# Seeding the residual into PSUM from ScalarE, and dividing the evictions between VectorE and ScalarE

**Trace summary.** The page is one execution under the profiler, slowest core; times in us unless marked ns, Lnnn a source line. Parts: engine busy times, 40 slices in busy tenths (PEclk is TensorE's granted clock), DMA queues, the critical chain, the costliest instruction groups (busy, mean ns, idle before and its releaser), DMA issues.

```text
span 1665.4 us, 16993 instructions
## 1 busy us (share of the span) xinstructions
PE 1556.7 (93%) x4448; PEld 508.2 (31%) x4448; DVE 1600.0 (96%) x966; ACT 1001.4 (60%) x1322; POOL 387.4 (23%) x423
## 2 busy tenths in 40 slices
PE   0499999999999999999999999999999999999998
PEld 0133323333333333333333333333333333333322
DVE  5799999999999999999999999999999999999996
ACT  4476674748657476674747657475674648667311
POOL 0303114232221312114231221322114230231320
PEclk9999999999999999999999999999999999999999
DMA  9667778878777777868868777777878868777334
GB/s 315 206 222 259 265 241 274 273 236 274 260 250 273 261 256 255 272 238 274 274 236 275 258 253 272 258 261 252 269 243 273 273 238 275 255 262 267 127 114 151
DMA packets 84046, 415.93 MB, mean 250 GB/s; under 512 B 9920, under 2 KB 10304, under 8 KB 59456
## 3 DMA queue, kind: packets, MB, share of 16 engines
q1 hardware_dynamic: 84032, 415.77, 74.5%
HBM read 214.40 MB, written 201.33 MB: 250 GB/s over the span
## 4 chain that ended last, share of the span: by engine, by line
PE 40%; DVE 31%; issue 19%; ACT 5%; DMA 2%; DVEq 1%; SPq 1%; POOL 1%; ACTq 0%; POOLq 0%
DVE z L481 10%; DVE q L468 7%; PE m L607 7%; DVE ring L500 7%; PE m L609 7%; PE m L592 6%; PE m L594 6%; DVE z L490 6%; PE m L608 6%; PE m L593 5%; ACT unused L328 3%; DMA ring<-x_dram 2%; ACT q L375 1%; DVEq L468 1%; PE small L578 0%
## 5 line engine op out<-in xcount | busy, mean ns | idle before, releaser
L328 ACT ACTIVATE unused<-ring 128x2048 uint8 (+1 forms) x372 | 708.6, 1905 | 67.5 <-DMA ring<-x_dram 46.5
L481 DVE TENSOR_TENSOR z<-q 128x2048 f32<-128x2048 f32 (+1 forms) x256 | 437.5, 1749 | 27.3 <-POOL q L285 27.0
L490 DVE SCALAR_TENSOR_TENSOR z<-ring,z 128x2048 f32<-128x2048 f32 (+1 forms) x256 | 437.2, 1747 | 0.0
L468 DVE TENSOR_TENSOR q<-ring 128x2032 f32 (+3 forms) x256 | 433.9, 1735 | 0.0
L284 POOL TENSOR_TENSOR q<-ring,mean 128x24 f32<-128x24 f32 (+1 forms) x128 | 192.4, 1503 | 950.2 <-ACT q L375 945.3
L383 ACT ACTIVATE ring<-m,bias 128x512 f32 (+1 forms) x256 | 173.9, 683 | 252.5 <-PE m L610 252.1
L592 PE MATMUL m<-z,wts 128*128 128x512 f32 x512 | 287.3, 643 | 22.9 <-DVE ring L500 22.5
L500 DVE SCALAR_TENSOR_TENSOR ring<-m,bias,ring 128x2048 f32 (+1 forms) x128 | 299.7, 2341 | 8.9 <-PE m L595 8.9
L607 PE MATMUL m<-z,wts 128*128 128x512 f32 x512 | 290.0, 648 | 0.0
L594 PE MATMUL m<-z,wts 64*128 64x512 f32 x512 | 287.6, 641 | 0.0
L595 PE MATMUL m<-z,wts 64*128 64x512 f32 x512 | 287.5, 641 | 0.0
(11 more groups left out here) (63 smaller groups left out, 590.2 us busy)
## 6 DMA issues: line engine op xcount, KB each, us to landing
out_dram<-ring SPq DMA_DIRECT2D x128, 1024.0 KB, 4.6
ring<-x_dram SPq DMA_DIRECT2D x32, 2176.0 KB, 8.6
out_dram<-ring SPq DMA_DIRECT2D x256, 256.0 KB, 4.8
ring<-x_dram SPq DMA_DIRECT2D x96, 544.0 KB, 10.3
ring<-x_dram SPq DMA_DIRECT2D x32, 1088.0 KB, 5.0
ring<-x_dram SPq DMA_DIRECT2D x16, 1152.0 KB, 7.8
ring<-x_dram SPq DMA_DIRECT2D x16, 1024.0 KB, 7.4
ring<-x_dram SPq DMA_DIRECT2D x16, 576.0 KB, 11.5
```

The source lines that it names most:

```text
L328: act.activation(unused[:, :], slot(img, k, RING * kind)[:, t, 1:1 + SLOT_ROWS, :].rearrange("p r c -> p (r c)"), ACT.Square if kind else ...
L468: dve.tensor_tensor(q[:, t, 1:SUB_ROWS + 1, 1:W], x9[:, t, 0:SUB_ROWS, 1:W], x9[:, t, 1:SUB_ROWS + 1, 0:W - 1], ALU.add).then_inc(ready, 1)
L481: dve.tensor_tensor(zs[:, t, :, :], q[:, t, 0:SUB_ROWS, 0:W], q[:, t, 1:SUB_ROWS + 1, 1:QW], ALU.add).then_inc(ready, 1)
L490: op = dve.scalar_tensor_tensor(out=zs, in0=here[:, t, :], scalar=5.0, in1=zs, op0=ALU.mult, op1=ALU.subtract)
```

**Starting point.**

- time, median of 3 runs: 1667.95 us (1667.69 to 1669.01)
- profiled execution: span 1665.4 us, 16993 instructions
- PE busy: 1556.7 us, 93% (the identity multiplication, line 608: 265.7 us)
- DVE busy: 1600.0 us, 96%
- ACT busy: 1001.4 us, 60%
- POOL busy: 387.4 us, 23%
- DMA: 250 GB/s over the span, 74.5% of 16 engines
- chain that ended last: PE 40%, DVE 31%, issue 19%, ACT 5%

**Reference program.**

```python
def _gn(v, G=32, eps=1e-5):
    g = v.reshape(B_, G, C_ // G, H_, W_)
    m = jnp.mean(g, axis=(2, 3, 4), keepdims=True)
    s = jnp.var(g, axis=(2, 3, 4), keepdims=True)
    return ((g - m) / jnp.sqrt(s + eps)).reshape(v.shape)

def _L0_conv_ref(x, merge_w, merge_b):
    lap = jnp.array([[0.0, -1.0, 0.0], [-1.0, 4.0, -1.0], [0.0, -1.0, 0.0]], dtype=x.dtype)
    edges = conv(x, lap per channel, padding=((1, 1), (1, 1)))
    out = x + edges
    y = conv 1x1(out, merge_w)            # 192 x 192 channels
    return y + merge_b[None, :, None, None]

x = x + _L0_conv_ref(_gn(x), L0_conv_merge_w, L0_conv_merge_b)
```

**Modification.** There is one PSUM tensor m of two tiles (h = 0, 1), each with the streams A top, A bottom and B. Before TensorE accumulates, ScalarE copies x into PSUM: in tile 0 for B (512 elements, seed_0), in tile 1 for all three streams (1536 elements, seed_1). The identity multiplication is gone. VectorE evicts A of tile 0 alone (bias and x added); ScalarE evicts B of tile 0, and A and B of tile 1. TensorE takes tile 1's multiplications in the reverse order of tile 0's. ScalarE's statistics are 16 units for an image, of 4096 elements (A) and 2048 (B) in turn, given to sub-tiles 0 to 5. The small chain for variance and reciprocal deviation moves from GpSimd to VectorE; GpSimd does both side columns of q in one instruction; the row above an image half is kept in a tensor of its own, top_row, and a slot has 17 rows in place of 18. wts and bias have two buffers. Stores of a sub-tile go after both evictions. The program is written out for all 16 images, without the hardware loops.

```diff
-        m1 = pb("m1", [P, 2, 2, TILE])
-        m2 = pb("m2", [P, 2, TILE])
+        m = pb("m", [P, 2, STREAMS, TILE])
...
+            def store(n, s):
+                g = n * SUBS + s
+                src = rows(n, s, 0, SUB_ROWS)
                 a, b = s * SUB, (s + 1) * SUB
-                sp.dma_start(out_half[img, 0:CA, :, a:b],
+                sp.wait_ge(a0_evacuated, g + 1)
+                sp.wait_ge(h1_evacuated, g + 1)
+                sp.dma_start(out_half[n, 0:CA, :, a:b],
...
+                first = ((n * STEPS + k) % RING) * SLOT + (s * SUB_ROWS) % SLOT_ROWS * W
+                left_right = bass.AP(ring, first, [[RING * SLOT, P], [STREAM, STREAMS], [W, SUB_ROWS], [2 * W - 1, 2]])
+                q_left_right = bass.AP(q, QW, [[STREAMS * QROWS * QW, P], [QROWS * QW, STREAMS], [QW, SUB_ROWS], [W, 2]])
+                pads = bass.AP(mean, 0, [[STREAMS, P], [1, STREAMS], [0, SUB_ROWS], [0, 2]])
...
+            def statistic(n, k, kind, part):
+                number = STATS * n + k * 4 + kind * 2 + part if n else k * 2 + part
+                act.wait_ge(loaded[k], landed(n, k))
+                if n and k == 0 and kind == 0 and part == 0:
+                    act.wait_ge(sums_ready, n)
+                wait_past(act, partial_ready, number - (STATS // 2 if n else 0))
+                planes = slot(n, k)[:, 2 * part:2 + part, 0:SLOT_ROWS, :].rearrange("p t r c -> p t (r c)")
+                size = (2 - part) * SLOT_ROWS * W
+                act.activation(unused[:, 0:size].rearrange("p (t f) -> p t f", t=2 - part), planes,
+                               ACT.Square if kind else ACT.Identity,
+                               accum_out=partials[:, kind, part, k:k + 1]).then_inc(partial_ready, 1)
...
+            def carry(n, s):
+                act.wait_ge(s_b_ready, n * SUBS + s + 1)
                 act.activation(q[:, :, 0, :], q[:, :, SUB_ROWS, :], ACT.Identity).then_inc(q_carried, 1)
-            def evacuate(img, s, h):
-                act.wait_ge(m2_ready[h], img * SUBS + s + 1)
-                if s == 0 and h == 0:
-                    act.wait_ge(bias_ready, img + 1)
-                dst = rows(img, s, h * TILE_ROWS, TILE_ROWS)[:, 2, :, :].rearrange("p r c -> p (r c)")
-                act.activation(dst, m2[:, h, :], ACT.Identity, bias=bias[:, 1:2]).then_inc(m2_evacuated[h], 1)
+            def seed_0(n, s):
+                if s == 0:
+                    act.wait_ge(loaded[0], landed(n, 0))
+                wait_past(act, b0_evacuated, n * SUBS + s)
+                act.activation(m[:, 0, 2, :], tile_rows(n, s, 0)[:, 2, :], ACT.Identity).then_inc(seeded[0], 1)
+            def seed_1(n, s):
+                wait_past(act, h1_evacuated, n * SUBS + s)
+                act.activation(m[:, 1, :, :], tile_rows(n, s, 1), ACT.Identity).then_inc(seeded[1], 1)
+            def evacuate_0(n, s):
+                act.wait_ge(b0_summed, n * SUBS + s + 1)
+                if s == 0:
+                    act.wait_ge(bias_ready, n + 1)
+                act.activation(tile_rows(n, s, 0)[:, 2, :], m[:, 0, 2, :], ACT.Identity,
+                               bias=bias[:, n % 2, 1:2]).then_inc(b0_evacuated, 1)
+            def evacuate_1(n, s):
+                act.wait_ge(h1_summed, n * SUBS + s + 1)
+                here = tile_rows(n, s, 1)
+                act.activation(here[:, 0:2, :], m[:, 1, 0:2, :], ACT.Identity, bias=bias[:, n % 2, 0:1])
+                act.activation(here[:, 2, :], m[:, 1, 2, :], ACT.Identity,
+                               bias=bias[:, n % 2, 1:2]).then_inc(h1_evacuated, 1)
+            summed_at = ((0, 1), (2, 3), (4, 5, 6), (7, 8), (9, 10, 11), (12, 13, 14, 15), (), ())
+            def next_statistics(n, s, second):
+                units = summed_at[s]
+                half = (len(units) + 1) // 2
+                for unit in units[half:] if second else units[:half]:
+                    k, kind, part = unit // 4, unit // 2 % 2, unit % 2
+                    statistic(n + 1, k, kind, part)
...
+            for n in range(B):
+                more = n + 1 < B
                 for s in range(SUBS):
+                    following = (n, s + 1) if s + 1 < SUBS else (n + 1, 0)
+                    if more and s == SUBS - 1:
+                        means_and_pads(n + 1)
+                        bottom_pads(n + 1)
+                        deviation(n + 1)
+                    if more:
+                        next_statistics(n, s, False)
+                    evacuate_0(n, s)
+                    if following[0] < B:
+                        seed_0(*following)
+                        if following[1] < SUBS - 1:
+                            carry(*following)
+                    if more:
+                        next_statistics(n, s, True)
+                        if s == SUBS - 1:
+                            scale_weights(n + 1)
+                    evacuate_1(n, s)
+                    if following[0] < B:
+                        seed_1(*following)
...
+            def evacuate_a0(n, s):
+                dve.wait_ge(a0_summed, n * SUBS + s + 1)
+                if s == 0:
+                    dve.wait_ge(bias_ready, n + 1)
+                dst = tile_rows(n, s, 0)[:, 0:2, :]
+                dve.scalar_tensor_tensor(out=dst, in0=m[:, 0, 0:2, :], scalar=bias[:, n % 2, 0:1], in1=dst,
+                                         op0=ALU.add, op1=ALU.add).then_inc(a0_evacuated, 1)
+
...
                 for s in range(SUBS):
+                    if s + 1 < SUBS:
+                        neighbours(n, s + 1)
                         if s == 0:
+                            total_bias(n)
+                        neighbour_sum(n, s + 1)
+                        evacuate_a0(n, s)
+                        stencil(n, s + 1)
+                        if s == SUBS - 2 and n + 1 < B:
+                            sum_partials(n + 1)
+                    elif n + 1 < B:
+                        neighbours(n + 1, 0)
+                        variance(n + 1)
+                        top_neighbours(n + 1)
+                        neighbour_sum(n + 1, 0)
+                        evacuate_a0(n, s)
+                        reciprocal_deviation(n + 1)
+                        stencil(n + 1, 0)
                     else:
+                        evacuate_a0(n, s)
...
+            def whole(n, g, h, seed_a):
+                zt = z[:, g % 2, :, h * TILE:(h + 1) * TILE]
+                w = wts[:, n % 2, :]
+                for t in range(2):
+                    pe.matmul(m[:, h, t, :], w[:, 0:CA], zt[:, t, :], start=not seed_a, stop=seed_a,
+                              skip_group_check=True)
+                return pe.matmul(m[:, h, 2, :], w[:, WTS_A + WTS_BA:WTS], zt[:, 2, :], start=False, stop=True,
+                                 skip_group_check=True)
+            def half_rows(n, g, h):
+                zt = z[:, g % 2, :, h * TILE:(h + 1) * TILE]
+                w_ba = wts[:, n % 2, WTS_A:WTS_A + WTS_BA]
+                pe.matmul(m[:, h, 0, :], w_ba[0:CB, :], zt[0:CB, 2, :], start=False, stop=True, skip_group_check=True)
+                return pe.matmul(m[:, h, 1, :], w_ba[CB:P, :], zt[CB:P, 2, :], start=False, stop=True,
+                                 skip_group_check=True)
+            def half_columns(n, g, h):
+                zt = z[:, g % 2, :, h * TILE:(h + 1) * TILE]
+                w_ab = wts[:, n % 2, CA:C]
+                pe.matmul(m[0:CB, h, 2, :], w_ab, zt[:, 0, :], start=False, stop=True, skip_group_check=True)
+                return pe.matmul(m[CB:P, h, 2, :], w_ab, zt[:, 1, :], start=False, stop=True, skip_group_check=True)
+            set_bits()
+            group_averages(0)
+            for n in range(B):
                 for s in range(SUBS):
+                    g = n * SUBS + s
                     if s == 0:
+                        mean_through_weights(n)
+                        pe.wait_ge(weights_ready, n + 1)
+                    pe.wait_ge(z_ready, g + 1)
+                    pe.wait_ge(seeded[0], g + 1)
+                    wait_past(pe, a0_evacuated, g)
+                    whole(n, g, 0, False)
+                    half_rows(n, g, 0).then_inc(a0_summed, 1)
+                    half_columns(n, g, 0).then_inc(b0_summed, 1)
+                    pe.wait_ge(seeded[1], g + 1)
+                    half_columns(n, g, 1)
+                    half_rows(n, g, 1)
+                    whole(n, g, 1, True).then_inc(h1_summed, 1)
+                    if s == SUBS - 2 and n + 1 < B:
+                        group_averages(n + 1)
...
-                pe.matmul(m2[:, h, :], ident[:, :], xt, start=False, stop=False)
```

More of the change, by code:

```diff
@@ L42 @@
 QW = W + 1
+QROWS = SUB_ROWS + 1
 WTS_A, WTS_BA, WTS_BB = C, CA, P
@@ L151, in rows @@
-        def rows(img, s, first, count):
-            r = 1 + (s * SUB_ROWS) % SLOT_ROWS + first
-            return slot(img, s * SUB_ROWS // SLOT_ROWS)[:, :, r:r + count, :]
+        bits_set = sem("bits_set")
+        seeded = [sem(f"seeded{h}") for h in range(2)]
```

(265 more changed lines are left out.)

314 lines of the change are left out of this document (92 added, 222 removed).

**Predicted.** VectorE was to bound the kernel: about 91 us of work, 3 at the carry and 3 to 4 at the border, about 97.5 us an image. Fifteen images save 34 us, the last some 6 more: 1630 us, between 1592 and 1668.

**Effect.** Run time went up by 3.0%.

| | before | after |
|---|---|---|
| time, median of 4 runs | 1668.28 us | 1717.76 us (1716.7 to 1723.2) |
| ratio to before | | 1.0304, 95% interval 1.0289 to 1.032 |
| span of the profiled execution | 1665.4 us | 1716.6 us |
| mean time of an image, from the sums of image 0 to those of image 15 | 99.8 us | 103.3 us |
| before the first sums | 49.6 us | 53.5 us |

The kernel became 3.0% slower. Of the 51.2 us between the two spans, 15 images account for +53.4, the head for +3.8 and the tail for -6.0.

What follows compares the result with a forecast made beforehand.

Steps and rivals of the forecast that it cites:

- 3 us at the carry and 3 to 4 us at the border: VectorE's waits for the carry and at the image's border, added to its 91 us of work for an image.
- 77 against VectorE's 67 us in sub-tiles 0 to 5: ScalarE, with all statistics in sub-tiles 0 to 5, needs some 77 us there against VectorE's 67; buffers hide part.
- VectorE sheds half of the eviction of A: VectorE loses some 1.15 us for each sub-tile, 9.2 us for an image, and gains some 2 us of other work.
- TensorE falls to about 80 us for an image: TensorE loses the identity multiplication, 265.7 us in all; worth nothing alone, since TensorE isn't the bound.
- The prices of ScalarE's pieces: On ScalarE, seeds of about 0.7 and 1.5 us and 1.1 us of A for each sub-tile, 26 us in all.
- the way to a slower kernel: ScalarE gets its loads later, 2 or 3 us more for each image: 101 us, 1683 us; chance of slower 0.16.
- ScalarE's own work as the cause: Rival from the follow-up runs: ScalarE's work, crowded in sub-tiles 0 to 5, sets the image; no chance given.

**Why the prediction was wrong.**

The forecast was 1630 us, from 97.5 us for an image; the kernel took 1717.8 us (1.0304 times the 1668.3 us before) and 103.3 us for an image.

- **The main cause.** ScalarE works its instructions in order, and the change puts on it, between statistics that wait for loads, the evictions, the seeds (its copies of x into PSUM) and the carry (its copy of one row of q to the next sub-tile, for which VectorE waits). A statistic waits for the load of a slot (16 rows); a sub-tile's last eviction stands behind it; the store waits for that eviction; the next load waits for the store. Twice in an image a store and a load, 21.3 and 19.2 us, lie in this loop, 40.5 us of one image of 104.2. With the late loads taken out of the statistics, and work and order kept, the kernel took 1631.3 us, 86 us less. In the kernel before, the same removal, together with writing out its hardware loops, was worth 2.4 us (1665.2 against 1667.6 us).
- **The step that failed is the one that sized VectorE's waits: "3 us at the carry and 3 to 4 us at the border"** (the border is where an image ends and the mean of the next is made). The border measured 3.5 us (2.7 for the mean and 0.8 for GpSimd). The carry measured 7.6 us for an image (114.2 us over 15), because the sum reckoned ScalarE's lag from its work alone, 77 against VectorE's 67 us in sub-tiles 0 to 5, and let no load enter it. Of the 5.8 us by which an image is longer than the 97.5 forecast, the carry is 4.6 and VectorE's own work 1.2. With the loads out of the way the total comes to 97.4 us, but in part by luck, since its terms miss both ways: VectorE's work 92 in place of 91 us, the carry 1.1 in place of 3 (16.2 us over 15), the border 4.2 in place of 3 to 4.
- **That VectorE sheds half of the eviction of A and that this is worth some 7 us for an image** was right as work. The eviction went from 2341 to 1274 ns, and without its waits an image of the kernel after would take VectorE 92.2 us (103.3 less 7.6 for the carry, 2.7 for the mean and 0.8 for GpSimd) against the 91 of the sum.
- **That TensorE falls to about 80 us for an image, and that this is worth nothing by itself,** was not tested alone. TensorE's busy time fell by 199 us, not by the 265.7 us of the identity multiplication, to 83 to 85 us for an image, at a mean clock of 0.922 in place of 0.994, and the kernel became slower.
- **The prices of ScalarE's pieces** were right: 1455 ns for the seed of 1536 elements and 1100 ns for the eviction of 1024, where 1.5 and 1.1 us had been reckoned. Their sum was a little high: ScalarE was busy 84.3 us in one image (692.95 to 796.70 us), where the forecast said about 87 although its own terms, 62.6 and 26 less 3, give 86; and 73.0 us over its sub-tiles 0 to 5 (to 777.84 us) in place of 77. So it was not more work than reckoned that made ScalarE late.
- **The rows had the warning.** ScalarE already waited 46.5 us for loads before. The prediction named that as the way to a slower kernel, with 101 us for an image and 1683 us, but as loads that would come 2 or 3 us later. (97.5 and 2 or 3 are 99.5 to 100.5; the size was also too small, for an image took 103.3 us.) They did not come later. Count from the start of VectorE's first pass for sub-tile 1: in the mean of the images the load of slot 3 was issued at 55.9 us before (without the first image) and at 55.3 after. From the last eviction of sub-tile 3 to the first statistic on slot 3 it was 19.1 us before (814.17 to 833.27) and 18.9 after (845.58 to 864.53), while VectorE's sub-tile shrank from 12.25 to some 11.3 us. So the statistics asked for the slot sooner, at 62.7 in place of 66.1 us, and found it at 68.0 in place of 68.8. And the carry had been well placed: before, it began right behind the statistic that had waited for slot 3, and VectorE's next pass, which needs it, began on time at 838.02 us. Timeline of ScalarE in the kernel before:

```profile
833.27 1.91 ACT L328 ACTIVATE unused<-ring 128x2048 uint8 x1 [2.83 <-DMA ring<-x_dram]
...
835.18 0.51 ACT L375 ACTIVATE q<-q 128x387 f32<-128x387 f32 x1
```

  After, the same wait is followed by two statistics (5.7 us), an eviction and a seed before the carry, and VectorE's next pass began 6.4 us late.

- **ScalarE's own work as the cause** is not enough, though what of it stands in the loop counts. With the statistics of the 128-channel streams cut to half of the rows, 197 us less of work on ScalarE, the kernel took 1633.6 us where 1600 would follow if ScalarE's work set the time, and its waits for loads grew from 100.6 to 143.0 us. That is as much as taking out the late loads brought: the loop is made of both.
- **The order is worth time by itself.** With one statistic moved from before the last eviction of sub-tile 3 to the start of sub-tile 4, no work taken away, the kernel took 1676.0 us, 42 us less than the change as made: the load of slot 3 was issued 3.2 us sooner and ScalarE's waits for loads fell to 28.4 us.

The Trainium skill says on the page "PSUM — Partial Sum Buffer", section "Engine vs sequencer instructions", that ScalarE's, VectorE's and GpSimd's queues are strictly first in, first out. The trace agrees: an eviction whose sums were ready at about 755.8 us began at 767.33, behind a statistic that had waited 5.35 us for its load.

What stays open: with the statistics on loaded slots the kernel still takes 97.4 us for an image where VectorE has 92 us of work. Some 3.3 us of that are the wait for the mean at the border (51.7 us less 1.8 for the first image, over 15). Whether another order of the statistics reaches this time with all loads in place was not tried.

**What to carry to other kernels.**

Before work is moved to an engine with room, look at what that engine waits for, not only at how busy it is: a wait that costs nothing on an idle engine delays everything queued behind it once that engine evicts or seeds for others. Follow the loop from the eviction that finishes a buffer, over its store and the next load into it, to the instruction that needs the data, and compare its length with the time that the faster kernel leaves for it; here some 19 us of store and load did not shrink when the sub-tiles did. An instruction that may wait for a load belongs behind the evictions that free the next buffer; here moving one such instruction behind them won back 42 of the 50 us lost.

**What the runs showed of the hardware.**

- A stall of TensorE of 7.5 us was followed by slow multiplications. Timeline of TensorE in the kernel after, four multiplications of 512 columns before and after a gap of 7.5 us:

```profile
758.39 1.99 PE L531 MATMUL m<-z,wts 128*128 128x512 f32 x4
...
768.73 3.75 PE L531 MATMUL m<-z,wts 128*128 128x512 f32 x4 [7.50 <-issue]
```

The granted clock was 1.00 from 754 to 761 us and 0.67 from 769 to 777 us, and for the whole run 0.922 where it was 0.994 before. The four multiplications took 1.99 us at the full clock, 2.4 GHz, and 3.75 us, almost twice as long, behind the gap, as at the lower level, 1.2 GHz; from 774.75 us on one of 512 columns took 0.59 us again, as before the gap. The clock is not the main cause of the loss: with the statistics on loaded slots the kernel is faster than the kernel before at a clock of 0.943. What the lower clock costs beside the waits no run shows.

- No cost of a hardware loop of 14 images was seen: written out, and with the waits for loads gone too, the kernel before is 0.15% faster (ratio 0.9975 to 0.9994). The Trainium skill says on the page "Runtime: NRT & Kernel Launch", section "Instruction fetch mechanics", that taken branches out of the prefetched window stall and that kernels therefore prefer to be unrolled; in this kernel, with a loop body of about 100 us, both edits together brought 0.25% at most, and no run has the written-out program alone.
